# Expert layer of a gated cross-attention block: down projection in plain fp32, only the gate/up weights split

### Which function is being tuned?

```python
x = x + tanh(g_xattn) * attention(layernorm(x), ctx)      # 16 heads, softmax rounded to 255 levels
h = layernorm(x).reshape(-1, 256)
shared = (silu(h @ sg.T) * (h @ su.T)) @ sd.T
shared = sigmoid(h @ shared_expert_gate.T) * shared
probs  = softmax(h @ router_w.T)
comb   = top 8 of probs, divided by their sum, 0 elsewhere  # [rows, 64]
for e in range(64):
    g, u = split(h @ gate_up[e].T, 2)                       # [rows, 64] each
    acc += (silu(g) * u) @ down[e].T * comb[:, e]
x = x + tanh(g_ffn) * (acc + shared)
```

### What was edited?

The down weights are no longer split, and neither is the activation that meets them: `aT` is one fp32 copy, and each group's down product is two plain fp32 matmuls instead of six fp32r ones. A set of split weights holds gate/up alone (8 KB a partition for both parts), and there are nine sets instead of six. The low parts are made by GpSimd for groups 2 and 3 and by VectorE for all others. The host lays out each group's gate/up and down weights as one tensor, loaded by one DMA instead of two; the last two tiles wait for `added`. `h2T_lo` is taken from `pat` in PSUM instead of from `h2T` in SBUF, and no longer waits for `h2T`.

```diff
-SETS = 6
+SETS = 9
...
-            return [(f"w_{x}{n}", [P, KD + 1, PIECE], F32R) for n in range(a, b) for x in ("hi", "lo")]
+            return [(f"w_{x}{n}", [P, KD, PIECE], F32R) for n in range(a, b) for x in ("hi", "lo")]
...
-              ("act_in", [P, 2, EG * I], F32), ("aT_hi", [P, 2, 2 * P], F32R),
-              ("aT_lo", [P, 2, 2 * P], F32R), ("aT_shared", [P, P], F32)]),
+              ("act_in", [P, 2, EG * I], F32), ("aT", [P, 2, 2 * P], F32)]),
...
-             split_specs(2, 4)),
-            ([("vT1", [P, NK], F32)], [("pT", [P, 2, VT, P], BF16)], split_specs(4, SETS)),
-            ([], [("kT", [P, 2, NK], BF16)], split_specs(0, 2)),
+             split_specs(3, 6)),
+            ([("vT1", [P, NK], F32)], [("pT", [P, 2, VT, P], BF16)], split_specs(6, SETS)),
+            ([], [("kT", [P, 2, NK], BF16)], split_specs(0, 3)),
...
-                    sp.dma_start(w[:, 0:KD, :], io["gate_up"][g].rearrange("(k p) n -> p k n", p=P)).then_inc(w_in[g], 16)
-                    sp.dma_start(w[:, KD, :].rearrange("p (k n) -> p k n", k=2),
-                                 io["down"][g].rearrange("(k p) n -> p k n", p=P)).then_inc(w_in[g], 16)
+                    sp.dma_start(w[:, :, :], io["experts"][g]).then_inc(w_in[g], 16)
...
-                for split_done in (w_high, w_low0, w_low1):
-                    sp.wait_ge(split_done, g - NW + 1)
+                sp.wait_ge(added, g - NW + 1)
...
             def split_weights(g):
                 pool.wait_ge(w_high, g + 1)
                 hi, lo = split[g % SETS]
-                nc.gpsimd.tensor_tensor(lo[:, 1, :], wbuf[g % NW][:, 1, :], hi[:, 1, :].bitcast(F32),
-                                        ALU.subtract).then_inc(w_low1, 1)
-                if 2 <= g < BEFORE:
-                    nc.gpsimd.tensor_tensor(lo[:, 0::KD, :], wbuf[g % NW][:, 0::KD, :], hi[:, 0::KD, :].bitcast(F32),
-                                            ALU.subtract).then_inc(w_low_pool, 1)
-
-            for g in range(BEFORE):
+                nc.gpsimd.tensor_tensor(lo[:, :, :], wbuf[g % NW][:, 0:KD, :], hi[:, :, :].bitcast(F32),
+                                        ALU.subtract).then_inc(w_low_pool, 1)
+
+            for g in range(2, BEFORE):
...
-                if BEFORE <= n + AHEAD < NEG:
-                    split_weights(n + AHEAD)
...
-                act.wait_ge(w_in[g], 32)
+                act.wait_ge(w_in[g], 16)
                 if g == 0:
                     act.wait_ge(scored, NSC * H)
-                if g == 2:
+                if g == 3:
                     act.wait_ge(packed, WG * H)
                     for done in unpacked15:
                         act.wait_ge(done, 1)
                     act.wait_ge(unpacked14, WG)
-                if g == 4:
+                if g == 6:
                     act.wait_ge(weighed, H)
                 if g >= SETS:
-                    act.wait_ge(added, g - SETS + 1)
-                nc.scalar.copy(split[g % SETS][0][:, :, :], wbuf[g % NW][:, :, :]).then_inc(w_high, 1)
+                    act.wait_ge(gu_ready, g - SETS + 1)
+                nc.scalar.copy(split[g % SETS][0][:, :, :], wbuf[g % NW][:, 0:KD, :]).then_inc(w_high, 1)
...
-                    if n - 2 < NEG:
-                        nc.scalar.copy(aT_hi[:, n % 2, :], pat[:, n % 2, 0:2 * P]).then_inc(aT_high, 1)
-                    else:
-                        nc.scalar.copy(aT_shared[0:I, :], pat[0:I, n % 2, 0:P]).then_inc(aT_high, 1)
+                    m, w = (P, 2 * P) if n - 2 < NEG else (I, P)
+                    nc.scalar.copy(aT[0:m, n % 2, 0:w], pat[0:m, n % 2, 0:w]).then_inc(aT_ready, 1)
...
-                        pe.wait_ge(w_low0, n + 1 if n < 2 else n + 3 - BEFORE)
-                    pe.wait_ge(w_low1, n + 1)
+                        pe.wait_ge(w_low_dve, n + 1 if n < 2 else n + 3 - BEFORE)
...
             def down(n):
-                pe.wait_ge(aT_high, n + 1)
-                if n < NEG:
-                    pe.wait_ge(aT_low, n + 1)
-                    for k in range(KD):
-                        mm = product(nc, pacc[:, 0:D], [t[:, n % 2, k * P:(k + 1) * P] for t in (aT_hi, aT_lo)],
-                                     [t[:, KD, k * D:(k + 1) * D] for t in split[n % SETS]],
-                                     start=(n == 0 and k == 0), stop=False)
-                else:
-                    mm = nc.tensor.matmul(pacc[:, 0:D], aT_shared[0:I, :], wbuf[n % NW][0:I, KD, 0:D],
-                                          start=False, stop=True)
+                pe.wait_ge(aT_ready, n + 1)
+                m = P if n < NEG else I
+                for k in range(KD if n < NEG else 1):
+                    mm = nc.tensor.matmul(pacc[:, 0:D], aT[0:m, n % 2, k * P:(k + 1) * P],
+                                          wbuf[n % NW][0:m, KD, k * D:(k + 1) * D],
+                                          start=(n == 0 and k == 0), stop=(n == NEG))
                 mm.then_inc(added, 1)
...
-                nc.vector.tensor_tensor(lo[:, 0::KD, :], wbuf[g % NW][:, 0::KD, :], hi[:, 0::KD, :].bitcast(F32),
-                                        ALU.subtract).then_inc(w_low0, 1)
+                nc.vector.tensor_tensor(lo[:, :, :], wbuf[g % NW][:, 0:KD, :], hi[:, :, :].bitcast(F32),
+                                        ALU.subtract).then_inc(w_low_dve, 1)
...
-            dve.wait_ge(h2T_ready, 1)
             dve.wait_ge(h2T_high, 1)
-            nc.vector.tensor_tensor(h2T_lo[:, :, :], h2T[:, :, :], h2T_hi[:, :, :].bitcast(F32),
+            nc.vector.tensor_tensor(h2T_lo[:, :, :], pat[:, 1, 0:D].rearrange("p (k n) -> p k n", k=KD), h2T_hi[:, :, :].bitcast(F32),
                                     ALU.subtract).then_inc(h2T_low, 1)
...
-            for n in range(NG + 1):
-                b = n % 2
-                if n < NG:
-                    w = (EG if n < NEG else 1) * I
-                    dve.wait_ge(silu_ready, n + 1)
-                    if n >= 2:
-                        dve.wait_ge(a_ready, n - 1)
-                    nc.vector.tensor_tensor(gu[:, b, 0:w], silu[:, b, 0:w], pgu[:, n % 4, w:2 * w], ALU.mult).then_inc(gu_done, 1)
+            for n in range(NG):
+                b, w = n % 2, (EG if n < NEG else 1) * I
+                dve.wait_ge(silu_ready, n + 1)
                 if n >= 2:
-                    dve.wait_ge(aT_high, n - 1)
-                    if n >= 4:
-                        dve.wait_ge(added, n - 3)
-                    nc.vector.tensor_tensor(aT_lo[:, b, :], pat[:, b, 0:2 * P], aT_hi[:, b, :].bitcast(F32),
-                                            ALU.subtract).then_inc(aT_low, 1)
+                    dve.wait_ge(a_ready, n - 1)
+                nc.vector.tensor_tensor(gu[:, b, 0:w], silu[:, b, 0:w], pgu[:, n % 4, w:2 * w], ALU.mult).then_inc(gu_done, 1)
...
-        "gate_up": gu.transpose(0, 4, 2, 1, 3).reshape(NEG, D, 2 * EG * I),
-        "down": g["L0_ffn_down_proj"].transpose(0, 2, 1).reshape(NEG, EG * I, D),
+        "experts": np.concatenate([
+            gu.transpose(0, 4, 2, 1, 3).reshape(NEG, KD, P, PIECE),
+            g["L0_ffn_down_proj"].transpose(0, 2, 1).reshape(NEG, 2, P, D).transpose(0, 2, 1, 3).reshape(NEG, 1, P, PIECE),
+        ], 1).transpose(0, 2, 1, 3),
```

More of the change, by code:

```diff
@@ L214, in program @@
             ffn[n] for n in ("on", "xT", "x1", "h2", "h2T", "h2T_hi", "h2T_lo", "y", "lmax", "probs", "psums", "top", "rest", "sig", "share"))
-        silu, gu, act_in, aT_hi, aT_lo, aT_shared = (
-            ffn[n] for n in ("silu", "gu", "act_in", "aT_hi", "aT_lo", "aT_shared"))
+        silu, gu, act_in, aT = (ffn[n] for n in ("silu", "gu", "act_in", "aT"))
         pgu, pat, pacc = (ffn[n] for n in ("pgu", "pat", "pacc"))
@@ L259, in program @@
         h2T_high, h2T_low = sem("h2T_high"), sem("h2T_low")
-        w_high, w_low0, w_low1, w_low_pool = sem("w_high"), sem("w_low0"), sem("w_low1"), sem("w_low_pool")
+        w_high, w_low_dve, w_low_pool = sem("w_high"), sem("w_low_dve"), sem("w_low_pool")
         routed, shifted, exped3, share_ready = sem("routed"), sem("shifted"), sem("exped3"), sem("share_ready")
@@ L263, in program @@
         gu_ready, silu_ready, gu_done = sem("gu_ready"), sem("silu_ready"), sem("gu_done")
-        a_ready, a_turned, aT_high, aT_low, added = (sem(n) for n in ("a_ready", "a_turned", "aT_high", "aT_low", "added"))
+        a_ready, a_turned, aT_ready, added = (sem(n) for n in ("a_ready", "a_turned", "aT_ready", "added"))
         y_ready, out_done = sem("y_ready"), sem("out_done")
@@ L920, in turn_act @@
                 if n >= 2:
-                    pe.wait_ge(aT_high, n - 1)
-                    pe.wait_ge(aT_low, n - 1)
+                    pe.wait_ge(aT_ready, n - 1)
                 for k in range(KD if n < NEG else 1):
```

### What did one profiled run look like?

One profiled execution on the slowest core, in us unless ns is written; L12 is line 12 of the kernel. 1 busy time (PEld: TensorE's weight loads), 2 busy tenths in 40 slices (PEclk: granted clock), 3 DMA queues, 4 the chain that ended last, 5 costly groups with the idle time before them and its releaser, 6 DMA issues.

```text
span 336.2 us, 6212 instructions; the slowest of 8 cores (325.9 to 336.2 us)
## 1 busy us (share of the span) xinstructions
PE 274.3 (82%) x2426; PEld 207.6 (62%) x2426; DVE 283.0 (84%) x473; ACT 220.0 (65%) x228; POOL 238.1 (71%) x165
## 2 busy tenths in 40 slices
PE   0579998799679998727888888888887857999996
PEld 0468787688568885404455555555555756777775
DVE  0487988999288989947999999999999986599982
ACT  3233434614244347966999999999999866587742
POOL 0428875677566766678778888888778868299991
PEclk9989999989969999967999999999999559699999
DMA  7850099836995576663789988644430099600000
GB/s 120 181 159 2 29 167 204 218 104 69 154 240 144 127 143 142 146 112 50 170 191 188 182 184 183 155 73 75 76 73 2 9 282 326 253 2 0 1 3 16
DMA packets 28445, 41.64 MB, mean 124 GB/s; under 512 B 3840, under 2 KB 20432, under 8 KB 27648
## 3 DMA queue, kind: packets, MB, share of 16 engines
q1 hardware_dynamic: 28416, 41.25, 56.7%
HBM read 30.95 MB, written 10.16 MB: 122 GB/s over the span
## 4 chain that ended last, share of the span: by engine, by line
DVE 42%; PE 30%; DMA 14%; ACT 5%; issue 3%; SPq 3%; POOL 1%; DVEq 0%; ACTq 0%; POOLq 0%
DVE s L1062 28%; DMA ctxc<-in_ctxT 6%; DMA wkv<-in_Wkv 4%; PE pgu L84 3%; PE pk L84 3%; DMA kT_parts<-turned 2%; PE pk L85 2%; PE pk L86 2%; PE pgu L86 2%; PE pgu L85 2%; DMA kT<-kT_parts 2%; DVE pT L1084 2%; PE pv L86 2%; PE pv L85 2%; PE pv L84 2%
## 5 line engine op out<-in xcount | busy, mean ns | idle before, releaser
L1062 DVE TENSOR_SCALAR_CACHE_REDUCE s<-ps 128x1024 f32<-128x1024 f32 (+2 forms) x112 | 117.9, 1106 | 6.9 <-PE ps L788 6.9
L491 POOL TENSOR_SCALAR pT<-words 128x2048 bf16<-128x2048 uint8 (+1 forms) x56 | 86.8, 1575 | 20.4 <-ACT words L603 20.4
L595 ACT ACTIVATE e<-s,bias,sq 128x6404 uint8<-128x6404 f32 x15 | 85.9, 5729 | 8.8 <-DVE bias L1053 8.8
L788 PE MATMUL ps<-kT,qT 128*128 128x512 bf16 (+1 forms) x208 | 63.8, 386 | 24.4 <-DVE s L1062 11.8
L435 POOL TENSOR_TENSOR kr<-kq 128x1024 f32<-128x1024 f32 (+1 forms) x13 | 24.3, 1869 | 27.7 <-DVE kq L1012 27.6
L788 PEld LDWEIGHTS ps<-kT,qT 128*128 128x128 bf16 x208 | 13.4, 98 | 47.5 <-DVE s L1062 28.2
L533 ACT ACTIVATE vT<-pv,bv 128x512 f32<-128x512 f32 (+1 forms) x25 | 15.7, 678 | 40.7 <-PE pv L86 40.7
L84 PE MATMUL pk<-wkv_hi,ctx_hi 128*128 128x256 f32 x94 | 32.9, 350 | 6.1 <-DVE kint L1005 6.1
L826 PEld LDWEIGHTS po<-v,pT 128*128 128x128 bf16 (+1 forms) x832 | 27.6, 98 | 11.4 <-DVE pT L1084 2.2
L809 PE MATMUL pw<-ident,e 128*128 128x128 f32 x192 | 31.2, 288 | 2.2 <-ACT words L603 1.1
L809 PEld LDWEIGHTS pw<-ident,e 128*128 128x128 f32 x192 | 25.1, 148 | 12.2 <-ACT e L620 1.7
(11 more groups left out here) (192 smaller groups left out, 681.2 us busy)
## 6 DMA issues: line engine op xcount, KB each, us to landing
kT_parts<-turned SPq DMA_DIRECT2D x12, 768.0 KB, 7.5
kT<-kT_parts SPq DMA_DIRECT2D x14, 600.4 KB, 6.2
w<-in_gate_up SPq DMA_DIRECT2D x16, 512.0 KB, 7.3
ctxc<-in_ctxT SPq DMA_DIRECT2D x12, 512.0 KB, 9.0
w<-in_down SPq DMA_DIRECT2D x16, 256.0 KB, 7.8
kT<-kT_parts SPq DMA_DIRECT2D x2, 480.0 KB, 6.8
wkv<-in_Wkv SPq DMA_DIRECT2D x2, 256.0 KB, 7.9
kT_parts<-turned SPq DMA_DIRECT2D x1, 390.0 KB, 8.3
```

The source lines that it names most:

```text
L491: nc.gpsimd.tensor_scalar(*unpacking(u % 2, g), 1.0, 0.0, ALU.mult, ALU.add).then_inc(unpacked, 1)
L595: nc.scalar.activation(e8[:, u % 2, :], s[:, u % 2, :], ACT.Exp, bias=bias[:, u % 2:u % 2 + 1], scale=sq[:, u:u + 1], accum_out=sums[:, u: ...
L788: mm = nc.tensor.matmul(ps[:, piece_buffer(u, c), b - a:b - a + m], qT[:, u, :], kT[:, u % 2, b:b + m], start=True, stop=True)
L1062: nc.vector.tensor_scalar(s[:, j, a:a + w], ps[:, piece_buffer(u, c), 0:w], 1.0, None, ALU.mult, ALU.max, accum_out=smax[:, j, c:c + 1]).t ...
```

### How long did it take before?

| | before |
|---|---|
| time, median of 3 runs | 338.44 us (336.56 to 341.71) |
| the profiled execution, span of the slowest core | 336.2 us (cores 325.9 to 336.2) |
| the same execution, its own time | 336.2 us by its span; no device time stands beside it |
| TensorE busy | 274.3 us, 82% |
| VectorE busy | 283.0 us, 84% |
| ScalarE busy | 220.0 us, 65% |
| GpSimd busy | 238.1 us, 71% |
| DMA | 41.64 MB, mean 124 GB/s |

### What was predicted before the run?

The prediction took TensorE to bound the expert layer's steady part. It summed 2.1 (entry), 2.5 (clock) and 0.8 us (groups) to 5.4, or 2.9 without the clock, and forecast 333.3 us, range 329.5 to 337.5.

### What happened to the run time?

Run time went down by 3.0%.

After the change the kernel took 331.76 us, the median of 4 runs (328.02 to 337.16), against 337.79 us for 4 runs of the kernel before. Two of the four runs after (335.05 and 337.16 us) fell while one die, half of the eight cores, ran at a lower granted clock; without disturbed runs the ratio is 0.9698, 95% interval 0.9628 to 0.9769: 3.0% faster, about 10 us where 5 were forecast.

The account below looks back on a forecast made before the run.

Parts of the forecast that it names:

- TensorE sets the pace of the groups; everything else that gets lighter is off the path: Expert layer's steady part: TensorE, busy 5.68 of 6.00 us, sets the pace; lightening the full VectorE and GpSimd gains nothing.
- The old down product costs TensorE 0.91 us a group, the new one 0.85: Expert groups: six split down products take about 0.91 us, two plain fp32 ones 0.85, saving about 0.05 a group.
- The outcome that was feared, fp32 at twice the cost: Groups: plain fp32 exposes weight loads and costs twice, 0.9 us more a group, 347 us; slower by over 2%: 0.05.
- Reading PSUM takes VectorE's subtraction `h2T_lo` from 2.58 to 0.42 us, and 2.1 us off the entry: Expert layer's entry: h2T_lo, just before the first gate/up product, gets shorter from PSUM, taking 2.1 us off the path.
- The clock stays up, worth some 2.5 us: Behind the entry's wait: TensorE's clock, granted at 0.50, stays up without the gap; some 2.5 us survives the router's chain.
- The slowest core counts: Whole kernel: the slowest of eight cores counts; cores differ by 10 us, so slightly under the full sum is taken.
- 0.8 in the groups: Expert layer's 16 groups: the cheaper down product saves about 0.05 us a group, 0.8 us in all.

### Why was the prediction right about the entry and wrong about the groups?

The main cause of the measured 3.0% is that the change takes most of GpSimd's work away. Before, GpSimd's two operations a group, the router's share and its part of the split, filled 2.80 us without a gap, and this was the period of a group; after, TensorE sets it at 2.47. Both directions were run. With GpSimd's part of the split left out of the old kernel's last ten groups, and TensorE's products as they were, the period fell to 2.31 us. With a GpSimd subtraction of the same size added to twelve groups of the new kernel it rose to 2.80 us on the mean, and the stretch from the first gate/up product to `y`, which the change had shortened by 4.4 us (45.90 to 41.50), grew again by 4.1. VectorE had been as full as GpSimd before (6.00 of 6.00 us); in that last run it was busy only 4.10 of 6.00 us and the group took 2.80 us all the same, so GpSimd was the one that set the pace.

Point by point:

- *TensorE sets the pace of the groups; everything else that gets lighter is off the path.* This is the step that failed. It rested on TensorE busy 5.68 of 6.00 us, but in the same stretch GpSimd, which the forecast had noted as full and then set aside, was busy 6.00 of 6.00 and waited for nothing, while TensorE's weight loads waited 0.27 us a group for GpSimd's result and 0.28 more under "issue". The gain per group was 0.33 us, not 0.05.
- *The old down product costs TensorE 0.91 us a group, the new one 0.85.* The second number held (0.86), the first did not: the time between the starts of the first down product and the next gate/up product included a wait. With GpSimd relieved, the six split products took 0.71 us. The plain fp32 product is thus 0.15 us slower a group for TensorE, and this price was covered by the wait that vanished. The outcome that was feared, fp32 at twice the cost, came true only by a sixth (0.15 of 0.9 us a group). The Trainium skill, "FP8 and Floating Point Precision", section "TensorE Precision Notes", counts four passes for true fp32. Two products of 256 columns, at one column a cycle of 2.4 GHz, would then be 0.853 us, an estimate worked out from that count; the trace agrees with 0.86.
- *Reading PSUM takes VectorE's subtraction `h2T_lo` from 2.58 to 0.42 us, and 2.1 us off the entry.* Right on the slowest core of the profiled run before, where the entry (from the attention's output to the first gate/up product) took 11.15 us and after the change 9.07 on the slowest core; but not a gain of 2.1 us on every core: over the eight the subtraction had taken 0.42 to 2.58, mean 1.26. Where it took 0.42 or 0.43, GpSimd had held up an earlier operation instead, the layer norm's last, 3.65 us in place of 0.41. With the PSUM source alone the mean entry gained 1.6 us, with the whole change 3.5. With four GpSimd subtractions added to the new kernel's entry 1.2 of the 3.5 were lost again, so the relief of GpSimd, which the forecast left out here too, is a part of its own. The Trainium skill, "SBUF — State Buffer", section "Who interferes with whom", says that a VectorE instruction with two SBUF inputs (beside a GpSimd instruction that reads SBUF), or in a 2-port mode, contends with GpSimd for a shared port pair as an exclusive lock, and one with at most one SBUF input outside those modes doesn't. The traces agree: 0.42 us from PSUM beside a running GpSimd subtraction, 2.58 from SBUF.
- *The clock stays up, worth some 2.5 us.* Right in kind: behind the wait it was granted at 0.50 on the slowest core before, where a gate/up product took 0.42 us (0.23 at full clock), and at 1.00 after the change. Before, the two cores with the latest clock needed 47.5 us from the first gate/up product to `y`, and the three that started at full clock 45.0, so 2.5 us is the price; but it had been paid in full on only two cores of eight, by 0.6 to 1.0 us on three, and is 0.9 us on the mean.
- *The slowest core counts.* The profiled slowest core gained 8.0 us in the expert layer. The attention's end scatters by 9 to 11 us over the cores, with the same mean of 269.1 us before and after; which core is last adds scatter to the metric, not gain. Of the 10 us measured, some 8 are thus found in the expert layer; the other 2 are within the interval of the measurement (2.4 us to either side) and were not traced to the change.

The forecast of 333.3 us lay close to the median of 331.76 partly by luck, as the two longer of the four runs lift that median; the other two took 328.02 and 328.47 us. The gain forecast, 1.5%, is half of the 3.0% measured. Where 2.1 us were forecast at the entry, 2.5 by the clock and 0.8 in the groups, the slowest cores of the two profiled executions differ by 2.1, 2.5 and 3.5; over the eight cores the means are 3.5, 0.9 and 3.5. The term that was mis-sized on either count is that of the groups, 2.7 us too small.

### What carries over to other kernels?

When several engines look full in a steady loop, ask which one waits for nothing: compare its own work per turn, start to start, with the turn's period. Here two engines waited for next to nothing, and only loading one while the other stayed light told them apart. TensorE, busy 95% of the time, waited a little for the same neighbour in every turn and was paced by it, and the time between two of its instructions (0.91 us) was not the price of the first (0.71). A lighter neighbour may then pay for a dearer operation on the busy engine: here TensorE's down product grew by 0.15 us a group and the group shrank by 0.33.

### What did the runs show of the hardware that was not expected?

VectorE and GpSimd slow each other in a pattern that jumps from operation to operation: a VectorE subtraction of 128x1024 took 1.23 us with GpSimd's part of the split left out and 2.16 on the mean beside it, GpSimd's `act_in` 0.61 or 1.59 us. A VectorE operation that starts just behind a GpSimd one can lose more than once: the layer norm's 0.41 us operation took 1.32 us where it ended just behind one GpSimd subtraction and 3.65 where it ended just behind the second of two in a row. Which it was differed between cores that run the same program.

A GpSimd that is too slow need not show in every turn: with a GpSimd subtraction added to twelve groups of the new kernel, TensorE ran three groups at 2.48 us and paid 1.3 us in the fourth, so that a window of one or two groups could have shown no loss at all.
